# More maxima of the next sequence beside the FFN, a first sequence with its own body, and mixing products in halves

## The diff under test

The first 28 instead of 21 score blocks of the next sequence lie beside the FFN (with one more, number 28, behind it), five in each of the first four blocks of the hidden layer and two in each of the last four, on banks 4 and 5 throughout. To give bank 4 up, the hidden sums from the fourth on alternate between banks 2 and 3. A looped sequence then has 35 maxima left in attention: three in each of steps 0 to 4, four in step 5, two in step 6, five in steps 7 and 8, four in step 9. The first sequence still begins with 21 done in the prologue and has 43 left, so its body is unrolled ahead of the loop on every engine. In the prologue each mixing sum is issued as two halves with a score between them, three more filler matmuls stand ahead of the transposed maxima, and in step 0 of attention the wait for the low parts of q and k is moved from the first block to the third.

```diff
 MG = GH * NT
-FFN_MAX = MG + 4
-LEAD = FFN_MAX + 1
-ONE_BANK = 12
+FFN_MAX, FFN_FIRST = 28, 5
+LEAD, LEAD_0 = FFN_MAX + 1, MG + 5
 STEPS = NG * NT
 ATT_STEP = 10
-STACK = 6
 NARROW = 12
...
         SUM, UP, LOW_SUM = (0, 1, 6, 7), (2, 3, 4), (4, 7)
-        def max_bank(n, first=False):
-            if n < MG and first:
-                return 4 + n % 3
-            if n < FFN_MAX:
-                return 5 if n < ONE_BANK else 4 + n % 2
-            return 5 if n < LEAD else 3 + n % 3
+        def max_bank(n, lead):
+            if n >= lead:
+                return (4, 5, 3)[(n - lead) % 3]
+            if n == lead - 1:
+                return 5
+            return 5 - n % 2 if lead == LEAD else 4 + n % 3 if n < MG else 4 + n % 2
+        def up_bank(k):
+            return UP[k] if k < 3 else UP[(k - 3) % 2]
         def scoresT_bank(n):
...
                     sp.dma_start(A["out"][b, P * i:P * (i + 1), :], h[:, i, :]).then_inc(h_free, 16)
-            with sp.Fori(0, B - 1) as b:
+            sequence(0, True)
+            with sp.Fori(1, B - 1) as b:
                 sequence(b, True)
...
                         wait("hid_l", k - GELUS + 1)
-                    act.activation(gelu[:, k % GELUS, :], bank[UP[k % 3]], ACT.Gelu, bias=b1_col[:, k:k + 1])\
+                    act.activation(gelu[:, k % GELUS, :], bank[up_bank(k)], ACT.Gelu, bias=b1_col[:, k:k + 1])\
                         .then_inc(S["gelu_made"], 1)
...
                     v_bias[:, :].rearrange("p (h d) -> p h d", d=HD), ALU.add).then_inc(S["v_made"], 1)
-            def max_of(wait, n, first=False):
+            def max_of(wait, n, lead=LEAD):
                 g = n // MG
...
                 wait("scores", n + 1)
-                dve.reduce_max(row_max[:, g % 2, at:at + 1], bank[max_bank(n, first)], axis=AX.X)\
+                dve.reduce_max(row_max[:, g % 2, at:at + 1], bank[max_bank(n, lead)], axis=AX.X)\
                     .then_inc(S["reduced"], 1)
...
             for n in range(MG):
-                max_of(first, n, True)
+                max_of(first, n, LEAD_0)
             mix_low(seq_waits(dve, 0, 1), 0, MIX_FIRST)
...
             mix_low(seq_waits(dve, 0, 1), 1, MIX_FIRST)
-            for n in range(MG, LEAD):
-                max_of(first, n)
+            for n in range(MG, LEAD_0):
+                max_of(first, n, LEAD_0)
             for n in (2, 3):
                 qk_low(first, n)
-            def sequence(b, more):
+            def sequence(b, more, lead=LEAD):
                 wait, wait_next = seq_waits(dve, b), seq_waits(dve, b, 1)
...
                 dve.wait_ge(ffn_l, 4)
-                for n in range(LEAD, NG * MG):
-                    max_of(wait, n)
-                    if n % MG == 2 and n > 2 * MG:
+                for n in range(lead, NG * MG):
+                    max_of(wait, n, lead)
+                    if n in (2 * MG + 4, 3 * MG + 1):
                         max_low(wait, n // MG - 1)
...
                 for k in range(NH - 1):
-                    beside = () if not more else range(3 * k, 3 * k + 3) if k < 4 else range(4 + 2 * k, 6 + 2 * k)
+                    beside = () if not more else range(FFN_FIRST * k, FFN_FIRST * (k + 1)) if k < 4 else range(12 + 2 * k, 14 + 2 * k)
                     for n in beside[:-1]:
...
                         mix_low(seq_waits(dve, b, 2), j)
-            with dve.Fori(0, B - 1) as b:
+            sequence(0, True, LEAD_0)
+            with dve.Fori(1, B - 1) as b:
                 sequence(b, True)
...
                 last.then_inc(S["qg_sum"], 1)
+            def mix_part(wait, j, part, banks):
+                for k in range(NT):
+                    last = pe.matmul(bank[banks[j]][:, P * k:T], onehot[:, k, P * j:P * (j + 1)],
+                                     toep[part][:, 0:T - P * k], start=(part == 0 and k == 0),
+                                     stop=(part == 1 and k == NT - 1))
+                if part:
+                    last.then_inc(S["mix_sum"], 1)
             def mix_product(wait, j, banks=MIX):
...
                 for part in range(2):
-                    for k in range(NT):
-                        last = pe.matmul(bank[banks[j]][:, P * k:T], onehot[:, k, P * j:P * (j + 1)],
-                                         toep[part][:, 0:T - P * k], start=(part == 0 and k == 0),
-                                         stop=(part == 1 and k == NT - 1))
-                last.then_inc(S["mix_sum"], 1)
+                    mix_part(wait, j, part, banks)
             def ev_product(wait, i, banks=EV):
...
                     qk_half(n, k)
-            def scores_for_max(b, ahead, n, first=False):
+            def scores_for_max(b, ahead, n, lead=LEAD):
                 g, hd, i = n // MG, n // NT % GH, n % NT
-                buffers = 3 if first and n < MG or n >= LEAD else 1 if n < ONE_BANK or n == FFN_MAX else 2
+                buffers = 3 if n > lead + 1 or lead == LEAD_0 and n < MG else 1 if n == lead - 1 else 2
                 if n >= buffers:
...
                 at = T * hd
-                pe.matmul(bank[max_bank(n, first)], q_stack[0:80, g % SLOTS, at + P * i:at + P * (i + 1)],
+                pe.matmul(bank[max_bank(n, lead)], q_stack[0:80, g % SLOTS, at + P * i:at + P * (i + 1)],
                           k_stack[0:80, g % SLOTS, at:at + T], start=True, stop=True).then_inc(S["scores"], 1)
...
             for n in range(MG):
-                scores_for_max(0, 0, n, True)
+                scores_for_max(0, 0, n, LEAD_0)
                 if n in (2, 4):
...
                     ev_product(second, n // 2 + 1, EV_FIRST)
-                elif n in (7, 10):
-                    j = (n - 7) // 3
-                    second("ev_made", ND + j + 1)
-                    mix_product(second, j, MIX_FIRST)
+                elif n in (7, 8, 10, 11):
+                    j, part = divmod(n - 7, 3)
+                    if not part:
+                        second("hot_made", NT)
+                        second("ev_made", ND + j + 1)
+                    mix_part(second, j, part, MIX_FIRST)
                 else:
                     keep_busy(7, 1)
+            keep_busy(7, 3)
             turn_max(first, 0)
-            scores_for_max(0, 0, MG)
+            scores_for_max(0, 0, MG, LEAD_0)
             keep_busy(7, 2)
             first("max_l", 1)
-            for n in range(MG + 1, LEAD):
-                scores_for_max(0, 0, n)
+            for n in range(MG + 1, LEAD_0):
+                scores_for_max(0, 0, n, LEAD_0)
                 keep_busy(7, 1)
...
             pe.wait_ge(ffn_set, 2)
-            def sequence(b, more):
+            def sequence(b, more, lead=LEAD):
                 wait, wait_next = seq_waits(pe, b), seq_waits(pe, b, 1)
...
                     last.then_inc(S["att_turned"], 1)
-                left = iter(range(LEAD, NG * MG))
-                def more_scores(count):
-                    for n in islice(left, count):
-                        scores_for_max(b, 0, n)
+                left = iter(range(lead, NG * MG))
+                def more_scores(s, i):
+                    if s < 5:
+                        count = (i < 3) if lead == LEAD else 1 + (i == 3 and s < 3)
+                    elif s == 6:
+                        count = (0, 0, 1, 1)[i] if lead == LEAD else (0, 0, 2, 2)[i]
+                    else:
+                        count = 1 + (lead == LEAD and i == 3 and s in (7, 8))
+                    for n in islice(left, int(count)):
+                        scores_for_max(b, 0, n, lead)
                 def between(s, i):
...
                             wait_next("ev_made", i + 1)
+                        if (s, i) == (0, 2):
+                            wait("qk_l", 3)
                         if more and (s, i) == (ATT_STEP + 2, 3):
...
                             wait_next("mix_l", ND)
+                        if (s, i) == (0, 2):
                             wait("qk_l", 4)
-                        if s < LAST:
-                            more_scores(2 if i == 3 and s in (0, 1, 2, STACK) else 0 if (s, i) == (STACK, 0) else 1)
+                        more_scores(s, i)
                         if s >= LAST and i == 2:
...
                         if k >= 3:
-                            wait("gelu_made", k - 2)
+                            wait("gelu_made", k - 2 if k < 5 else k - 1)
                     for n in range(first, end):
...
                             wait("xT_l" if c else "xT_h", ND + j + 1)
-                        pe.matmul(bank[UP[k % 3]], w1[a][:, j, P * k:P * (k + 1)], xT[c][:, j, :],
+                        pe.matmul(bank[up_bank(k)], w1[a][:, j, P * k:P * (k + 1)], xT[c][:, j, :],
                                   start=(n == 0), stop=False)
...
                         wait("even1_made", k // 2 + 1)
-                    pe.matmul(bank[UP[k % 3]], even1[0:LR, P * k:P * (k + 1)], low1[0:LR, :],
```

(27 more changed lines are left out.)

## The program it belongs to

```python
# x: (4, 512) token ids
e = one_hot(x, 256)
layer_one = einsum('ts,bsv->btv', pos_embd, e)          # tril of v[rel]
K, Q = layer_one @ Wk.T, e @ Wq.T
att = where(causal, einsum('btv,bsv->bts', Q, K), 0.0)
h = einsum('bts,bsv->btv', att, e @ Wv.T) + 0.001

x = layernorm(h)
q, k, v = split(x @ qkv_w.T + qkv_b)                    # 16 heads of 16
p = softmax(q @ k.T / sqrt(16))
h = h + (p @ v) @ out_w.T + out_b

x = layernorm(h)
lt = x[:, 1:17]; even, odd = lt[:, ::2], lt[:, 1::2]
m1 = outer(even[:, :4], odd[:, :4]); m2 = outer(even[:, 4:], odd[:, 4:])
f = gelu(x @ W1.T + scale * x @ m1.T + b1)              # 1024 wide
h = h + f @ W2.T + scale * f @ m2.T + b2
```

## Baseline

| | |
|---|---|
| time, median of 3 runs | 505.63 us (505.58 to 507.52) |
| profiled execution | 501.12 us, span 499.4 us |
| TensorE busy (PE) | 470.5 us, 94% |
| TensorE weight loads (PEld) | 329.5 us, 66% |
| VectorE busy (DVE) | 333.4 us, 67% |
| ScalarE busy (ACT) | 276.2 us, 55% |
| maxima, L686, 256 reductions on VectorE | 164.3 us, 684 ns each, idle ahead of them 52.1 us |
| scores for the maxima, L1033, 256 matmuls | 105.6 us, 420 ns each |
| transposed scores, L1108, 256 matmuls | 101.8 us, 433 ns each |
| mean granted TensorE clock | 0.988 of full speed |

### Its profile

One profiled execution on the slowest core, in us unless ns is written; L12 is line 12 of the kernel. 1 busy time (PEld: TensorE's weight loads), 2 busy tenths in 40 slices (PEclk: granted clock), 3 DMA queues, 4 the chain that ended last, 5 costly groups with the idle time before them and its releaser, 6 DMA issues.

```text
span 499.4 us, 8201 instructions
## 1 busy us (share of the span) xinstructions
PE 470.5 (94%) x2664; PEld 329.5 (66%) x2664; DVE 333.4 (67%) x714; ACT 276.2 (55%) x493; POOL 63.0 (13%) x88
## 2 busy tenths in 40 slices
PE   4989699999999999999999999999999999997994
PEld 2977455575778855575778855575778855435784
DVE  3685878745877888745877888744877887714524
ACT  6664247675354377675354377675354377783440
POOL 4128000000300320000300320000300320001200
PEclk9999969999999999999999999999999999999999
DMA  7527114000350234000350234000350234000001
GB/s 222 190 41 87 43 22 66 3 2 22 71 57 1 42 66 64 1 1 21 71 55 0 41 66 64 1 1 21 71 55 0 41 67 65 3 1 2 0 1 42
DMA packets 14836, 21.12 MB, mean 42 GB/s; under 512 B 3168, under 2 KB 7136, under 8 KB 14816
## 3 DMA queue, kind: packets, MB, share of 16 engines
q1 hardware_dynamic: 14816, 20.87, 23.3%
HBM read 5.92 MB, written 2.10 MB: 16 GB/s over the span
## 4 chain that ended last, share of the span: by engine, by line
PE 77%; DVE 7%; DMA 5%; issue 3%; ACT 3%; SPq 3%; POOL 1%; DVEq 1%; POOLq 0%
PE bank L1108 11%; PE bank L1119 10%; PE bank L1033 10%; PE bank L1274 10%; PE bank L1285 10%; PE bank L913 7%; DMA q_stack<-qk_l 4%; PE bank L1014 4%; DVE row_max L686 3%; PE bank L939 2%; PE bank L949 2%; PE bank L997 2%; PE bank L931 2%; PE bank L1198 2%; SPq L270 1%
## 5 line engine op out<-in xcount | busy, mean ns | idle before, releaser
L686 DVE TENSOR_REDUCE row_max<-bank 128x1 f32<-128x512 f32 x256 | 164.3, 684 | 52.1 <-PE bank L1033 51.0
L503 ACT ACTIVATE probs<-bank 128x512 f32<-128x512 f32 x256 | 138.4, 604 | 72.5 <-PE bank L1108 71.9
L1033 PE MATMUL bank<-k_stack,q_stack 80*128 80x512 f32 x256 | 105.6, 420 | 3.8 <-DVE qk_l L670 1.7
L1108 PE MATMUL bank<-q_stack,k_stack 98*128 98x512 f32 x256 | 101.8, 433 | 0.3 <-ACT probs L503 0.2
L1108 PEld LDWEIGHTS bank<-q_stack,k_stack 98*128 98x128 f32 x256 | 46.5, 193 | 58.8 <-ACT probs L503 38.7
L1119 PE MATMUL bank<-probs,v_ext 128*32 128x512 f32 x512 | 69.0, 612 | 0.7 <-ACT probs L503 0.7
L1033 PEld LDWEIGHTS bank<-k_stack,q_stack 80*128 80x128 f32 x256 | 49.8, 195 | 23.8 <-DVE row_max L686 11.5
L1285 PE MATMUL bank<-w_h,hot 128*128 128x272 f32 x256 | 57.1, 289 | 0.0
L361 POOL TENSOR_TENSOR rstd<-var_eps,minus_half 128x2 f32<-128x2 f32 x16 | 11.7, 730 | 259.6 <-DVE var_eps L637 259.6
L1285 PEld LDWEIGHTS bank<-w_h,hot 128*128 128x128 f32 x256 | 43.6, 189 | 1.2 <-ACT hot L538 0.8
L1285 PE MATMUL bank<-w_l,hot 128*128 128x272 f32 x128 | 36.9, 288 | 0.0
(11 more groups left out here) (175 smaller groups left out, 758.5 us busy)
## 6 DMA issues: line engine op xcount, KB each, us to landing
k_stack<-qk_h SPq DMA_DIRECT2D x32, 128.0 KB, 3.9
q_stack<-qk_h SPq DMA_DIRECT2D x32, 128.0 KB, 4.9
k_stack<-qk_l SPq DMA_DIRECT2D x16, 128.0 KB, 4.4
q_stack<-qk_l SPq DMA_DIRECT2D x16, 128.0 KB, 5.3
out_dram<-h SPq DMA_DIRECT2D x16, 128.0 KB, 3.8
probs<-in_idx_dram SPq DMA_DIRECT2D x5, 256.0 KB, 3.3
probs<-in_wqkvT_dram SPq DMA_DIRECT2D x1, 768.0 KB, 6.4
probs<-in_w2T_dram SPq DMA_DIRECT2D x1, 768.0 KB, 9.4
```

Source lines behind the costliest of these rows:

```text
L503: act.activation(probs_ring[:, s % PROBS, i, :], bank[scoresT_bank(n)], ACT.Exp, scale=float(HD) ** -0.5).then_inc(S["exped"], 1)
L686: dve.reduce_max(row_max[:, g % 2, at:at + 1], bank[max_bank(n, first)], axis=AX.X)\
L1033: pe.matmul(bank[max_bank(n, first)], q_stack[0:80, g % SLOTS, at + P * i:at + P * (i + 1)], k_stack[0:80, g % SLOTS, at:at + T], start=Tr ...
L1108: pe.matmul(bank[scoresT_bank(n)], k_stack[0:STK, g % SLOTS, T * i + P * kb:T * i + P * (kb + 1)], q_stack[0:STK, g % SLOTS, T * i:T * (i ...
```

## Measured

The kernel now needs 0.66% more time.

| | before | changed |
|---|---|---|
| time, median of 20 runs each | 505.61 us (501.45 to 510.52) | 507.73 us (504.67 to 511.57) |
| profiled execution | 501.12 us, span 499.4 us | 505.77 us, span 504.0 us |

The ratio is 1.0066, 95% interval 1.0033 to 1.0098: the change made the kernel slower by 0.7%. Executions of one kernel differ by up to 9 us together with their mean granted clock, and the ratio leaves out those over 1.5% above the fastest of their kernel, three of the kernel before, so that it stands above the 1.0042 of the two medians.

The account below looks back on a forecast made before the run. TensorE was taken to bound the kernel where the change acts, held up by VectorE's maxima. Gains of 2.4 (loop net), 3.3 (held clock) and 0.8 us (less prologue idle) sum to 6.5 us: 499.1 us, range 496.0 to 505.0.

Parts of the forecast that it names:

- the stall that fewer maxima remove from attention: First four attention steps: TensorE held up by VectorE's maxima; about 1.9 us goes in each of three sequences, 5.7 us.
- a clock that holds through the first attention: Granted clock no longer 0.50 from about 61 to 70 us; worth 3.3 us, chance 0.6.
- a shorter wait on the low parts of q and k: Prologue: filler products, mixing sums in halves and a later wait for the low parts leave 0.8 us less idle.
- a later wait on the stacks: Attention: fourth group's rows are requested after step 3, TensorE waits for them; 0.6 us given back, three times.
- the eight products that leave: Eight products move from attention into the FFN: 1.9 us there, the same that leaves attention.
- TensorE's own need: Attention step with three maxima: TensorE needs 2.65 us, VectorE 1.8 us.
- 0.5 us of waits: FFN: subtraction ends just when its product is due, bank 4 waits for the third gelu; 0.5 us, three times.
- the loop's net: Three sequences: 5.7 us of stall removed, less 1.8 us for stack rows and 1.5 us in the FFN, gains 2.4 us.
- The prediction's strongest case for slower: FFN: VectorE falls behind, holding each down product 0.6 us, 7.2 us in all, clock still dropping: 509.6 us; slower 0.07.

## Looking back

### Why the prediction was wrong

The forecast was 499.1 us, 1.3% faster; measured were 507.73 us against 505.61 us, 0.7% slower. Two steps failed. The prediction put nothing down for writing the first sequence's body out ahead of the loop, and this is the largest loss: VectorE stands still for 4 us at its branch back, the jump from the end of the loop to its start. And it took the stall that fewer maxima remove from attention at 1.9 us a sequence, where 0.9 us came.

Three parts, each measured by itself, make up the result:

- The prologue part (mixing sums in halves, three more filler products, a later wait for the low parts of q and k) gains 1.2%: 497.8 us with it alone against 503.6 us.
- The new schedule of the maxima (28 instead of 21 ahead) loses 0.9%: 501.9 against 497.9 us, both with the prologue part and without a loop; 3.5 us in the profiled spans.
- Writing the first body out ahead of the loop loses about 0.9%: a ratio to before of 1.0066 with the loop and 0.9976 without any; 5.8 us in the profiled spans.

Each of these ratios is known to 0.3% to 0.5%. Without the branch back the change would still have gained 0.2% and not 1.3%.

**The branch back: missed.** With the first body in front, VectorE's loop begins at instruction 299 of its stream instead of 94. At the branch from the second to the third sequence its next instruction came 4.5 us later, where the kernel before needed 0.3 us. TensorE ran out of free banks and waited 2.1 us, the granted clock fell to 0.50, its 1.2 GHz level, for 6.8 us, and this sequence took 117.9 us, the one before it 113.7. That is 4.2 us; the two profiled spans differ by 4.7 us. In the kernel before no instruction transfer at all is traced between 164 and 392 us, that is, in the second and third pass of the loop; in the changed kernel there are transfers in every sequence, and one, at 291.4 us, lies between VectorE's branch and its next instruction. Such a transfer lies there at all five branches back of VectorE that took over 4 us in the runs, and at none of the four that took 0.3 us.

Three runs hold this up. The kernel before with nothing but its first body written out was 1.2% slower (509.9 against 503.6 us) and had the same idle time in the same place. The changed kernel without any loop took 501.9 us and had none. And the kernel before with already met waits put into VectorE's prologue, which only push its loop to instruction 299, idled 4.5 us behind both of its branches back and lost 6.1 and 5.2 us in the two sequences behind them; there TensorE's code was untouched, so VectorE's loop alone is enough. The Trainium skill says in "Runtime: NRT & Kernel Launch", section "Instruction fetch mechanics", that a taken branch whose target is not in the window of loaded code makes the engine fetch it before it goes on, and that prefetching is sequential only. With that rule the traces agree so far that a transfer lies between the branch and the next instruction; that the target had left the window is not seen in them.

Not settled are two things: why a loop at instruction 94 stays loaded and one at 291 or 299 does not, and why the load takes 4 us when one transfer takes 0.3 us. The DMA engines were full of stack rows and output at that time (mean share 1.08 from 289 to 291 us, 0.03 from 293 us on, where VectorE goes on), but no run was made with them empty.

The idle time costs what it does by the schedule. With no maximum in attention step 1 VectorE idled for 4.0 us just the same, but TensorE had only three maxima to hand over in that time, which three banks hold; it did not wait, the clock stayed at 1.00, and the third sequence took 113.4 instead of 117.9 us.

**The prologue: right in size.** The prediction gave 0.6 to a clock that holds through the first attention, and it held in the profiled execution (1.00 where it had been 0.50). It is not shown for all: in half of the 20 executions the mean granted clock was 0.981 to 0.986, lower than the 0.991 of the profiled one, and where it fell in them is not traced. The expected gain was 3.3 us for the clock and 0.8 us for a shorter wait on the low parts of q and k. The prologue part alone brought 4.5 us up to the first FFN where the clock held (in a kernel without a loop) and 2.7 us where it was low for 6.8 us. In the changed kernel only 2.9 us are left at that point, since the first sequence pays 1.4 us for the new schedule. 1.05 us of them is a wait at step 4 for the rows of the second group's maxima, whose low part is now taken after number 36 instead of 34.

**Attention of a looped sequence: mis-sized.** The prediction took 1.9 us of stall on VectorE as gain per sequence, less 0.6 us for a later wait on the stacks, beside the 1.9 us of the eight products that leave: 3.2 us. Without a loop on either side attention shrank by 2.1 us (66.15 to 64.08 us). Steps 0 to 3 went from 13.46 to 10.94 us; seven products fewer are 1.6 us of this, so the stall gave back 0.9 us and not 1.9. One reason is that the prediction counted TensorE's own need too low: a step with three maxima took 2.84 us where no wait is traced in it, not 2.65, and this part of the step is not VectorE's to give back. The other is that the third group's rows are needed in step 1 instead of step 2, while the DMA that brings them is still under way: 0.2 us of waiting there without a loop, 0.5 us in the changed kernel's second sequence, which also waited 0.4 us for the second group's maxima at step 4. Later steps took back some more: the rows for the fourth group came 0.3 us late at step 6, inside the 0.6 us predicted, and steps 7 and 8, now with five maxima each, take 3.54 us instead of 3.06, 0.48 us for one product of 0.24, as the fifth product waits for VectorE to free its bank. With no maximum in step 1 both early waits went and the second sequence still took 113.7 us: the time saved early was met again as a wait on the fourth group's rows, 0.25 us, and as work in step 4.

**The FFN: nearly right.** Predicted were 1.9 us for the eight products and 0.5 us of waits; from the FFN transpose to the next attention it was 2.8 us more (46.1 to 48.9 us). A block of the first four takes 4.62 us instead of 3.95, of which two more products are 0.47. The rest goes with VectorE's subtraction, which ends at 143.99 us in the first block, 0.15 us ahead of the product that needs it:

```profile
143.31 0.68 DVE L862 TENSOR_TENSOR hot<-probs,hot 128x512 fp32r<-128x512 f32 x1
```

```profile
143.67 0.40 PE L1043 MATMUL bank<-k_stack,q_stack 80*128 80x512 f32 x1
144.14 0.36 PE L1307 MATMUL bank<-w_h,hot 128*128 128x272 f32 x1
```

The two matmuls start 0.47 us apart; in the kernel before the same two are 0.34 us apart. That the subtraction causes this is read from these times; no run took it away. So the loop's net, forecast as a gain of 2.4 us over three sequences (0.8 each), was a loss of 0.7 us a sequence even without the branch.

**The slow side.** The prediction's strongest case for slower was VectorE too slow in the FFN for 7.2 us. That was not it: it cost under 1 us a sequence there. The same engine was behind the largest loss, but by its code, not by its work.

### What to carry to other kernels

Where a loop's body is written out once more in front of it, look in the trace at every engine's first instruction behind each branch back, and at the instruction transfers in the later passes. A loop that needed no transfer may need one from its new place, and an engine at 66% busy can then stop the one that sets the time. Take a change of several parts apart by stage: here a gain of 1.2% in a few lines of the prologue was more than eaten up by a reordering of the loop and by the unrolling that it needed. And work that only moves between two stages which the same engine bounds gains no more than the stall it removes, and needs every row that it reads to have landed for the earlier place.

### What the runs showed of the hardware

- VectorE's branch back took 0.3 us when its loop began at instruction 94 and 4.4 to 5.5 us when it began at 291 or 299, with 290 instructions in the loop in all cases. The branches of ScalarE took 0.2 us in all of these runs, also where a body written out ahead of it had pushed its loop back.
- 410 waits on conditions that had long been met, built as 205 instructions, started 0.1 us apart on VectorE. The last 145 of them took 14.5 us in its prologue, and TensorE waited 7.1 us for it.
- A kernel with four bodies written out was as fast as the same kernel with three of them in a loop that stayed loaded: ratios to before of 0.9885 and 0.9881, each known to 0.5%.
- An idle time of 2 to 3.5 us of TensorE in a stretch that is otherwise full went with 6.8 to 10.2 us at a granted clock of 0.50 in the changed kernel, in the one with its first body written out, and at both branches of the one with the moved loop. Where no maximum lay in attention step 1, the same idle time of VectorE, 4.0 us, did not reach TensorE, and the clock stayed at 1.00.
